# Row loads two steps ahead, overlapped keys, and POOL filling the rows of the first node steps in a four-layer graph network

## Chip, core and metric

One core of a Trainium2 chip. Its engines run separate instruction streams joined by semaphores: TensorE (PE), VectorE (DVE), ScalarE (ACT), GpSimd (POOL) and SyncE (SP, which here only issues DMAs). The metric is the device time of one execution in microseconds (us); lower is better.

## The reference

The input is a graph of 6250 nodes with 64 features each and 200000 edges sorted by destination. Four layers follow each other, each as `x = layernorm(x + layer(x))`:

```python
x = _layernorm(x + _L0_gnn_ref(x, src, dst, L0_W, L0_b))      # [x | mean of x[src] over edges] @ W.T + b
x = _layernorm(x + _L1_gnn_ref(x, edge_weight, src, dst))     # mean of x and two weighted, normalized propagations
x = _layernorm(x + _L2_gnn_ref(x, edge_weight1, src, dst, W1, b1, W2, b2))
x = _layernorm(x + _L3_gnn_ref(x, edge_index, ...))           # two SAGE convolutions, 64 -> 128 -> 64, relu between

def _L2_gnn_ref(h, e, src, dst, W1, b1, W2, b2):              # an MLP for every edge, summed at its destination
    x = jnp.concatenate([h[src], h[dst], e], axis=1)
    m = jax.nn.relu(x @ W1 + b1) @ W2 + b2
    return jax.ops.segment_sum(m, dst, num_segments=h.shape[0])
```

## The kernel before

Nodes stand as 50 blocks of 125, and node work goes by groups of five blocks, ten groups. Each engine's stream is written out by hand in the order in which it runs; nothing reorders it later. Nearly every line sits in a function of one engine's block, and a semaphore count is all that ties two engines.

The stages in order of time are these. Up to 218 us the edges are prepared, and POOL gathers the rows of packed edges by node (L923). In the **keys** (218 to 302 us, `keys`, DVE; `turn_keys`, PE) ten chunks of five blocks are handled: DVE marks unused places of a chunk (L1887, L1890) and signals PE; PE turns the chunk into PSUM (L1298); DVE splits the turned weights into three bf16 parts (L1898 to L1906) and signals that the PSUM is free. PSUM has two buffers for this, and two chunks share a semaphore of the gathers. Meanwhile POOL splits `xcur` into bf16 parts (L570 to L578, `parts_rdy`), which PE needs from the second block of the next stage on.

In the **build** (305 to 1188 us) PE makes two dense matrices from one-hots that DVE makes (L1928 to L1935), edge counts and edge weights, 50 blocks by 6250 columns; ACT evacuates them (L1054) and SP stores them to DRAM. Beside it PE already multiplies the counts with the rows of x for L0 (L1306), and DVE reduces each block's sums into `sums0` (L1941, `dense_used`).

Then come **L0's node steps**, one for each group: DVE fills `cat` with the scaled sums and a copy of the group's rows (`to_cat`, L2006, L2007), PE turns `cat` (L1421), ACT copies the turned rows to `catT` (L1085), PE multiplies them with W (L1440), and DVE finishes the group: residual sum (L2063), mean, variance (L2051), the square root on ACT (L1076), and the new rows (L2055). Ahead of the first step DVE makes the tables of a later sort (`sort_tables`, L2156 to L2168), splits the e values into three bf16 parts (L570 to L578 on `edge_room`), and adds the bias to all of x (L2353).

**L1A and L1B** (1289 to 2205 us) are two passes over the dense weights: SP loads the matrix by blocks of 3.1 MB (L696), PE multiplies (L1381), and in between DVE and PE sort the edges of 30 of the 50 blocks within each block (the `PE_BLOCKS`), writing them to `sorted_edges` and `sorted_slots`.

**L2** (2205 to about 3395 us) goes over the edges in 60 steps, six for a group. A group has two blocks whose edges POOL gathers from a table in DRAM (L943, eleven indirect DMAs of 128 rows a step, into a ring of four message buffers) and three whose sorted edges PE handles by one-hots: two steps of 25 slots to a block, 128 edges to a slot. For these SP loads two rows of keys broadcast over 125 partitions into the tiles that DVE then turns into one-hots in place (`load_unit`, L792, 781 KB each; the e values at L794; the slot keys of a block at L788). The tiles have three buffers (HRING); the slot keys have two. DVE's loop `edges_dve` makes, in the step c, the row one-hots of step c+1 (`unit_hots`, L2285), the slot one-hots of step c (`unit_slot_hots`, L2296), those of POOL's edges (L2317), and adds the table's part to the arrived messages (`arrive`, L2324). `hot` (L2303) makes the destination one-hots of POOL's blocks. PE expands the edges (L1591, L1594), ACT applies the relu (L1181), PE collects (L1562).

SP loads step u after these waits: DVE has made the row one-hots of step u-2, PE is done with step u-3, and, where u begins a block, DVE has made the first slot one-hot of the block's forerunner's last step:

```python
if u >= 2:
    sp.wait_ge(unit_hot, u - 1)
if u >= HRING:
    sp.wait_ge(unit_ps, SUB_AT[u - HRING + 1])
...
        if b:
            sp.wait_ge(unit_slots, LAST_SUB[b - 1] - (NPP // SUB - 1) + 1)
```

**L3A and L3B** follow to 3897 us, dense passes over the counts. The change does not touch them.

## Time and profile before

| what | value |
|---|---|
| median of three runs | 3897.06 us (3891.34 to 3904.34) |
| the profiled execution's own time | 3898.39 us |
| its span in the trace | 3896.6 us |
| mean granted clock of PE | 0.904 |
| busy: PE, DVE, ACT, POOL | 3131.5, 2246.7, 1009.4, 1048.2 us |
| stage 218 to 300: PE, DVE, POOL busy | 34.95, 39.09, 63.00 us of 82 |
| stage 300 to 1200 | 863.05, 612.00, 72.00 us of 900 |
| stage 1200 to 1290 | 35.52, 60.88, 0.00 us of 90 |
| stage 1290 to 1745 | 404.16, 321.20, 0.00 us of 455 |

The busy time of an engine is a mean over stages that have different limits. In the build PE is busy nearly throughout; in the keys, in L0's node steps and in L2 no engine is, and there the waits tell more than the shares. A wait is put down to the engine that signalled last.

### The profile page before, as it was taken

The page shows a single profiled execution, that of the slowest core. Times are in us where ns is not written, and L with a number is a line of the kernel's source. Part 1 is how long each engine was busy: PE and PEld are TensorE (multiplying, and loading weights), DVE is VectorE, ACT ScalarE, POOL GpSimd, SP SyncE. Part 2 cuts the span into 40 slices and gives each one's busy share as a digit, 9 for nine tenths or more (in the row PEclk, how much of TensorE's full clock was granted, in tenths as well). Part 3 has the DMA queues.
Part 4 walks back from the last instruction along what each step waited for, and adds up shares of the span by engine and source line. Part 5 has one row for each costly group of instructions (what it writes and reads, how often), then busy time and mean ns, then how long its engine had stood idle before and what let it go on. Part 6 is the DMA issues. An engine that isn't in the chain of part 4 may idle for free.

```text
span 3896.6 us, 127249 instructions
## 1 busy us (share of the span) xinstructions
PE 3131.5 (80%) x56384; PEld 2959.3 (76%) x56384; DVE 2246.7 (58%) x3169; ACT 1009.4 (26%) x2184; POOL 1048.2 (27%) x932
## 2 busy tenths in 40 slices
PE   0758999999994789888888566767777767799898
PEld 0758999999994788888888566666666666798898
DVE  8956677676675677667777544455454455511122
ACT  0006777777771000000000011211211211100000
POOL 5577000000000000000000376666666666201100
PEclk9978999999996899999999788888888888899999
DMA  4315777777775699988888444444444444488797
GB/s 123 101 37 187 280 284 285 265 283 267 276 278 203 258 398 400 365 356 342 347 356 346 162 126 133 120 120 118 127 121 131 125 118 120 142 323 302 262 381 317
DMA packets 285691, 904.35 MB, mean 232 GB/s; under 512 B 97945, under 2 KB 162703, under 8 KB 256851
## 3 DMA queue, kind: packets, MB, share of 16 engines
q1 hardware_dynamic: 235802, 857.37, 57.1%
q0 software_dynamic: 35520, 36.44, 6.1%
q8 instruction: 420, 6.88, 0.7%
q10 hardware_dynamic: 13832, 2.70, 0.4%
q14 instruction: 117, 0.95, 0.1%
HBM read 644.17 MB, written 252.83 MB: 230 GB/s over the span
## 4 chain that ended last, share of the span: by engine, by line
PE 43%; DMA 20%; DVE 16%; issue 13%; DVEq 3%; SPq 2%; ACT 1%; POOLq 1%; POOL 0%; ACTq 0%
DMA stream<-sorted_edges 13%; PE ps L1333 13%; PE ps L1381 7%; PE ps L1306 5%; PE ps L1376 5%; DMA stream<-a_weights 4%; PE ps L1484 3%; PE ps L1562 2%; DVE operand_room L2218 2%; DMA a_counts<-stream 1%; PE ps L1591 1%; PE ps L1259 1%; PE ps L1594 1%; DVE operand_room L2235 1%; DMA node_room<-sorted_edges 1%
## 5 line engine op out<-in xcount | busy, mean ns | idle before, releaser
L943 POOL DMA_INDIRECT stream<-table,stream x660 | 756.4, 1146 | 2202.1 <-DMA stream<-dst_run 1814.2
L1333 PE MATMUL ps<-operand_room 64*128 64x50 bf16 (+1 forms) x18750 | 635.5, 221 | 24.6 <-DVE operand_room L1935 15.8
L1333 PEld LDWEIGHTS ps<-operand_room 64*128 64x128 bf16 x18750 | 613.3, 163 | 50.8 <-issue 12.6
L1381 PE MATMUL ps<-stream,node_room 125*64 125x125 f32 x10000 | 575.7, 276 | 47.7 <-DMA stream<-a_weights 40.5
L1381 PEld LDWEIGHTS ps<-stream,node_room 125*64 125x64 f32 x10000 | 553.7, 140 | 57.7 <-DMA stream<-a_weights 45.5
L1054 ACT CAST stream<-ps 128x500 bf16<-128x500 f32 (+2 forms) x700 | 431.4, 633 | 203.8 <-PE ps L1333 162.9
L1562 PE MATMUL ps<-node_room 128*64 128x125 f32 x2400 | 246.6, 319 | 275.0 <-DVE node_room L2296 199.9
L1054 ACT COPY stream<-ps 128x500 f32<-128x500 f32 (+2 forms) x700 | 422.4, 620 | 0.0
L1562 PEld LDWEIGHTS ps<-node_room 128*64 128x64 f32 x2400 | 180.9, 159 | 291.1 <-DVE node_room L2296 203.8
L1376 PE MATMUL ps<-operand_room,stream 125*125 125x192 bf16 x3750 | 322.0, 248 | 4.4 <-POOLq L579 4.4
L1181 ACT ACTIVATE node_room<-ps 128x320 f32<-128x320 f32 x300 | 131.4, 438 | 740.7 <-PE ps L1594 738.7
L1376 PEld LDWEIGHTS ps<-operand_room,stream 125*125 125x125 bf16 x3750 | 317.0, 138 | 4.6 <-POOLq L579 4.6
L2285 DVE TENSOR_SCALAR stream<-stream,node_f 125x3200 bf16<-125x3200 bf16 x40 | 43.1, 1078 | 458.9 <-DMA stream<-sorted_edges 458.9
L1935 DVE TENSOR_TENSOR operand_room<-operand_room,node_room 128x2400 bf16<-128x2400 bf16 x200 | 280.1, 1401 | 0.0
L1928 DVE TENSOR_TENSOR operand_room<-high_iota,node_room 128x800 bf16<-128x800 bf16 x200 | 115.0, 575 | 266.4 <-PE ps L1333 266.4
L1306 PE MATMUL ps<-edge_room,stream 125*125 125x192 bf16 x2500 | 254.4, 254 | 0.5 <-ACT stream L1054 0.5
L1931 DVE TENSOR_TENSOR operand_room<-low_iota,operand_room 128x2000 bf16<-128x2000 bf16 x200 | 238.8, 1194 | 0.0
L1591 PE MATMUL ps<-operand_room,stream 125*128 125x64 bf16 x3000 | 222.8, 203 | 8.3 <-DVEq L2286 8.3
L1306 PEld LDWEIGHTS ps<-edge_room,stream 125*125 125x125 bf16 x2500 | 216.6, 139 | 7.5 <-ACT stream L1054 0.7
L1594 PE MATMUL ps<-edge_room,stream 128*128 128x64 bf16 x3000 | 220.6, 202 | 0.0
L1484 PE MATMUL ps<-operand_room 128*125 128x128 bf16 x1980 | 152.2, 241 | 70.5 <-DVEq L2243 70.5
L1591 PEld LDWEIGHTS ps<-operand_room,stream 125*128 125x128 bf16 x3000 | 171.1, 104 | 47.7 <-issue 47.7
(292 smaller groups left out, 4199.1 us busy)
## 6 DMA issues: line engine op xcount, KB each, us to landing
stream<-a_weights SPq DMA_DIRECT2D x100, 3125.0 KB, 14.2
a_weights<-stream SPq DMA_DIRECT2D x500, 312.5 KB
stream<-a_counts SPq DMA_DIRECT2D x100, 1562.5 KB, 9.0
a_counts<-stream SPq DMA_DIRECT2D x500, 156.2 KB
stream<-sorted_edges SPq DMA_DIRECT2D x80, 781.2 KB
node_room<-sorted_edges SPq DMA_DIRECT2D x40, 781.2 KB
stream<-dst_run SPq DMA_DIRECT2D x20, 1031.2 KB
stream<-table,stream POOLq DMA_INDIRECT x660
```

Of the source, the lines that this page charges most:

```text
L943: pool.indirect_dma_start(emsg[s][:, t, :], None, tables[L2][:, :], bass.IndirectOffsetOnAxis(src_t[j % 3][:, at:at + 1], 0))\
L1054: ins = act.copy(place, psum)
L1306: ins = pe.matmul(ps_low[jj % 2][0:Q, :], h_of[0:Q, h, :], parts[L0][h // PART][0:Q, h % PART, :], start=h == 0, stop=h == NPP - 1)
L1333: ins = pe.matmul(out if step == 0 else out[:, 1:2], low[s][rows_a, :, t], planes[s][rows_a, t // TI, what, :, t % TI], start=step == 0, s ...
L1376: ins = pe.matmul(ps_sum[SUM_BANK[MATRIX[k]][b]][0:Q, 0:3 * D], a[0:Q, h, :], parts[k][h // PART][0:Q, h % PART, :], start=h == 0, stop=h ...
L1381: ins = pe.matmul(ps_sum[SUM_BANK[MATRIX[k]][b]][half:half + D, 0:Q], tab_in_of(k)[0:Q, h, :], a[0:Q, h, :], start=h < 2, stop=h >= NPP - 2)
L1484: ins = pe.matmul(ps_half, half_vals[:, t // 2, :, :, t % 2].rearrange("p i s -> p (i s)"), hot_rank[:, t // 2, :, t % 2], start=t == 0, s ...
L1562: return pe.matmul(sums[half * D:(half + 1) * D, m * Q:(m + 1) * Q], rows_of, hots, start=first, stop=last)
L1591: pe.matmul(ps_unit[w % URING][:, m * D:(m + 1) * D], hot_p[c % HRING][0:Q, some], pparts[0:Q, lo + m, v * D:(v + 1) * D], start=v == 0, s ...
L1594: ins = pe.matmul(ps_unit[w % URING][:, m * D:(m + 1) * D], hot_q[c % HRING][:, some], qparts[:, PE_BLOCKS[b], v * D:(v + 1) * D], start=F ...
L1931: v.tensor_tensor(low[s][:, 0:Q, :], low_iota[:, 0:Q, :], lo_key[:, at].unsqueeze(1).to_broadcast([P, Q, BT]), ALU.is_equal)
L1935: v.tensor_tensor(planes[s][:, :, 1:4], planes[s][:, :, 0:1].to_broadcast(shape), w_key[:, at_w].unsqueeze(3).to_broadcast(shape), ALU.mul ...
```

## The change

It has four parts. **Loads of L2**: the slot keys get a third buffer, SP's waits for row one-hots and slot one-hots go, and each of the three row buffers has a semaphore of its own that counts its loads; DVE's row one-hots of step c+1 move to behind `arrive(c)`. **Keys**: marking and splitting become two functions, a chunk is marked before the one ahead of it is split, and PSUM is signalled free after the second of five split operations. **Tables**: `sort_tables` moves from before L0's node steps to the start of L1A, its split of the e values to the end of group 1 of L1A, and SP's store of the split values from behind the first group's loads of L1A to behind the fourth's. **POOL**: a new function `first_cats` adds the bias and fills `cat` in L0's node steps; DVE's addition and `to_cat` go there.

```diff
-        slot_key = [in_room(stream, room((NPP + 1) // 2), NPP, BF16) for _ in range(2)]
+        slot_key = [in_room(stream, room((NPP + 1) // 2), NPP, BF16) for _ in range(3)]
...
-        slot_in = sem("slot_in")
-        unit_in = [sem(f"unit_in{s}") for s in range(2)]
+        unit_in = [sem(f"unit_in{s}") for s in range(HRING)]
...
-                if u >= 2:
-                    sp.wait_ge(unit_hot, u - 1)
                 if u >= HRING:
                     sp.wait_ge(unit_ps, SUB_AT[u - HRING + 1])
...
-                        if b:
-                            sp.wait_ge(unit_slots, LAST_SUB[b - 1] - (NPP // SUB - 1) + 1)
-                        sp.dma_start(slot_key[b % 2], slots_d[b]).then_inc(slot_in, 16)
+                        sp.dma_start(slot_key[b % 3], slots_d[b]).then_inc(unit_in[u % HRING], 16)
...
-                            if k == L1A:
-                                store_e()
                             load_sort(first // 2 * 3 + 2)
                             for g in range(1, GROUPS):
                                 load_a(k, g)
+                                if k == L1A and g == 3:
+                                    store_e()
...
+            def first_cats():
+
+                pool.wait_ge(dense_used, NPP)
+                for g in range(GROUPS):
+                    pool.tensor_tensor(grp(keep, g), grp(xcur, g), row_bc(ROW_B0), ALU.add)
+                    if g:
+                        pool.wait_ge(turned, g)
+                    pool.tensor_tensor(cat[0:Q, :, D:2 * D], grp(sums0, g), per_node(dinv, g), ALU.mult)
+                    pool.tensor_copy(cat[0:Q, :, 0:D], grp(xcur, g))
+                    pool.drain()
+                    pool.sem_inc(cat_rdy, 1)
...
+                for c in range(KCH + 1):
+                    if c < KCH:
+                        mark_far(c)
+                    if c:
+                        split_weights(c - 1)
...
-                v.wait_ge(e_moved, 16)
-                split(v, [e_pieces[:, i, :] for i in range(3)], e_all[:, :], e_all[:, :], e_split)
                 v.wait_ge(tables_rdy, 4)
...
+                    if k == L1A and g == 1:
+                        v.wait_ge(e_moved, 16)
+                        split(v, [e_pieces[:, i, :] for i in range(3)], e_all[:, :], e_all[:, :], e_split)
...
-                    if 0 <= c + 1 < NCH:
-                        unit_hots(c + 1)
                     if 0 <= c + 1 < NCH:
                         local_keys(c + 1)
...
                         arrive(c)
+                    if 0 <= c + 1 < NCH:
+                        unit_hots(c + 1)
...
-                    sort_tables()
-
-                v.tensor_tensor(keep[0:Q], xcur[0:Q], row_bc(ROW_B0, NPP), ALU.add)
...
-                        elif k == L0:
-                            for ahead in (0, 1) if g == 0 else (g + 1,) if g + 1 < GROUPS else ():
-                                to_cat(k, ahead, mode)
-                        else:
+                        elif k != L0:
                             take_sums(k, g, mode)
```

The order of the instructions shows it at three places. On SP, in L2, the loads of two steps before (slot keys L788, rows L792, e values L794):

```order
L792 DMA stream<-sorted_edges 125x3200 [waits sorted_out1,unit_ps,unit_hot]
L792 DMA stream<-sorted_edges 125x3200
L794 DMA stream<-sorted_edges 3x3200
L727 TENSOR_LOAD bstart_i
L727 ISA x2
L762 REGISTER_ALU [waits q_done,hot_rdy]
L762 DMA stream<-dst_run 125x4224
L764 DMA stream<-e_rows 3x4224
L788 DMA stream<-sorted_slots 128x50 [waits unit_slots,unit_ps,unit_hot]
L792 DMA stream<-sorted_edges 125x3200 [waits sorted_out0]
L792 DMA stream<-sorted_edges 125x3200
L794 DMA stream<-sorted_edges 3x3200
```

and the same loads now (L780, L784, L786):

```order
L784 DMA stream<-sorted_edges 125x3200 [waits sorted_out1,unit_ps]
L784 DMA stream<-sorted_edges 125x3200
L786 DMA stream<-sorted_edges 3x3200
L723 TENSOR_LOAD bstart_i
L723 ISA x2
L758 REGISTER_ALU [waits q_done,hot_rdy]
L758 DMA stream<-dst_run 125x4224
L760 DMA stream<-e_rows 3x4224
L780 DMA stream<-sorted_slots 128x50 [waits unit_ps]
L784 DMA stream<-sorted_edges 125x3200 [waits sorted_out0]
L784 DMA stream<-sorted_edges 125x3200
L786 DMA stream<-sorted_edges 3x3200
```

The order of the loads is the same; the waits on `unit_hot` and `unit_slots` are gone, that on `unit_ps` (PE) stays.

On DVE, in L2, a step before (L2285 row one-hots, L2296 slot one-hots, L2317 those of POOL's edges, L2324 the arrival):

```order
L2303 TENSOR_SCALAR stream<-stream,node_f 125x4224 [waits bc_in]
L2285 TENSOR_SCALAR node_room<-node_room,node_f 125x3200 [waits unit_in0]
L2285 TENSOR_SCALAR node_room<-node_room,next_of 125x3200
L2296 TENSOR_TENSOR node_room<-slot_f,stream 128x625 [waits unit_done,slot_in] x4
L2296 TENSOR_TENSOR cat<-slot_f,stream 128x625 [waits unit_done,slot_in]
L2317 TENSOR_TENSOR stream<-slot_f,stream 128x1375 [waits s_done]
L2324 TENSOR_TENSOR stream<-stream 128x704 [waits q_used,got3]
L2285 TENSOR_SCALAR stream<-stream,node_f 125x3200 [waits unit_in1]
L2285 TENSOR_SCALAR stream<-stream,next_of 125x3200
```

and now (L2297, L2307, L2328, L2335 are the same four):

```order
L2314 TENSOR_SCALAR stream<-stream,node_f 125x4224 [waits bc_in]
L2307 TENSOR_TENSOR node_room<-slot_f,stream 128x625 [waits unit_done] x4
L2307 TENSOR_TENSOR cat<-slot_f,stream 128x625 [waits unit_done]
L2328 TENSOR_TENSOR stream<-slot_f,stream 128x1375 [waits s_done]
L2335 TENSOR_TENSOR stream<-stream 128x704 [waits q_used,got3]
L2297 TENSOR_SCALAR node_room<-node_room,node_f 125x3200 [waits unit_in2]
L2297 TENSOR_SCALAR node_room<-node_room,next_of 125x3200
```

The pair of row one-hots stood ahead of the slot one-hots and now stands behind the arrival, with a semaphore for each buffer.

On DVE, from the last sums of the build (L1941) into L0's first node step before; L2353 is the bias, L2006 and L2007 the fill of `cat`, L2063 the start of the finish:

```order
L2160 MEMSET operand_room 128x50
L2161 MEMSET operand_room 128x1
L2162 MEMSET operand_room 128x1
L2164 MEMSET operand_room 128x1 x2
L2166 MEMSET operand_room 128x3 x2
L2168 MEMSET low_iota 128x50
L2353 TENSOR_TENSOR node_room<-xcur,rows 125x3200
L2006 TENSOR_TENSOR cat<-node_room,dinv 125x5x64
L2007 COPY cat<-xcur 125x5x64
L2006 TENSOR_TENSOR cat<-node_room,dinv 125x5x64 [waits turned]
L2007 COPY cat<-xcur 125x5x64
L2063 TENSOR_TENSOR r<-ps,node_room 125x320 [waits prod]
```

and now, from the last sums (L1952) on; L2074 is the start of the finish:

```order
L1952 TENSOR_REDUCE node_room<-ps 125x64 [waits dense_done] x2
L2074 TENSOR_TENSOR r<-ps,node_room 125x320 [waits prod]
L2054 TENSOR_REDUCE stat<-r 125x5
L2056 TENSOR_SCALAR stat<-stat 125x5
L2058 TENSOR_TENSOR r<-r,stat 125x320
L2060 TENSOR_TENSOR sq<-r 125x320
L2062 TENSOR_REDUCE var<-sq 125x5
L2064 RECIPROCAL stat<-std 125x5 [waits std_rdy]
L2066 TENSOR_TENSOR xcur<-r,stat 125x320
L2074 TENSOR_TENSOR r<-ps,node_room 125x320 [waits prod]
```

The tables, the bias and the fills are gone from this place of DVE, and the split of e above them. On POOL stands now, ahead of the gathers of L2 (L943 bias, L946 and L947 the fill):

```order
L943 TENSOR_TENSOR node_room<-xcur,rows 125x320 [waits dense_used]
L946 TENSOR_TENSOR cat<-node_room,dinv 125x5x64
L947 COPY cat<-xcur 125x5x64
L943 TENSOR_TENSOR node_room<-xcur,rows 125x320
L946 TENSOR_TENSOR cat<-node_room,dinv 125x5x64 [waits turned]
L947 COPY cat<-xcur 125x5x64
```

## Rows read from the trace of the kernel before

**Rows 1.** windows of the core, L2: us, then busy (count) by engine, clock, DMA, GB/s

```profile
2205.00:3345.00 1140.00, 810.71 (x14720) 722.99 (x14721) 556.69 (x681) 214.33 (x428) 752.59 (x656) 0.84 0.43 124
```

**Rows 2.** waits in L2, engine line <- releaser: us, times, longest

```profile
DVE stream L2285 <- DMA stream<-sorted_edges: 442.7, 38, 18.6
POOL stream L943 <- PE ps L1562: 196.8, 37, 13.5
```

**Rows 3.** waits of SP's queue in L2, the same columns

```profile
SPq L787 <- DVE node_room L2296: 555.9, 28, 26.6
SPq L789 <- PE ps L1594: 103.9, 20, 6.6
```

**Rows 4.** chain that ended last, two issue pieces: start, us, what

```profile
2361.11 8.71 issue
...
3176.93 8.74 issue
```

**Rows 5.** DMA queues, 2361 to 2479: packets, MB, share of 16 engines

```profile
q1 hardware_dynamic: 2884, 12.02, 26.2%
```

**Rows 6.** DMA queues, 2838.7 to 2903, the same columns

```profile
q1 hardware_dynamic: 1631, 7.60, 29.5%
```

**Rows 7.** groups of instructions, the gathers: busy, mean ns, idle and releasers

```profile
L943 POOL DMA_INDIRECT stream<-table,stream x660 | 756.4, 1146 | 2202.1 <-DMA stream<-dst_run 1814.2 <-PE ps L1562 198.6 <-issue 189.3
```

**Rows 8.** timeline, three gathers of POOL: start us, us, instruction [idle <-releaser]

```profile
214.17 1.57 POOL L923 DMA_INDIRECT stream<-packed,node_at  x1 [0.30 <-issue]
...
220.62 1.21 POOL L923 DMA_INDIRECT stream<-packed,node_at  x1 [0.30 <-issue]
...
2252.99 1.94 POOL L943 DMA_INDIRECT stream<-table,stream  x1 [0.30 <-issue]
```

**Rows 9.** timeline of DVE in the keys, first, sixth and last chunk

```profile
227.99 0.49 DVE L1898 CAST node_room<-ps 128x320 bf16<-128x320 f32 x1 [3.55 <-PE ps L1298]
...
229.62 0.49 DVE L1904 TENSOR_TENSOR stream<-stream,node_room 128x320 f32<-128x320 f32 x1
...
268.26 1.02 DVE L1904 TENSOR_TENSOR stream<-stream,node_room 128x320 f32<-128x320 f32 x1
...
299.52 0.49 DVE L1898 CAST node_room<-ps 128x320 bf16<-128x320 f32 x1 [3.50 <-PE ps L1298]
```

**Rows 10.** timeline of POOL, the last gather and the last splits

```profile
250.20 1.21 POOL L923 DMA_INDIRECT node_room<-packed,node_at  x1 [0.30 <-issue]
...
291.00 0.80 POOL L576 TENSOR_TENSOR total<-total,edge_room 125x320 f32<-125x320 f32 x1
291.93 0.45 POOL L578 CAST edge_room<-total 125x320 bf16<-125x320 f32 x1
```

**Rows 11.** timeline of PE, first matmuls of block 1

```profile
320.29 3.27 PE L1333 MATMUL ps<-operand_room 64*128 64x100 bf16 x96 [0.70 <-DVE operand_room L1935]
```

**Rows 12.** timeline of DVE around L0's node steps

```profile
1187.72 0.36 DVE L1941 TENSOR_REDUCE node_room<-ps 125x64 f32<-125x192 f32 x1 [4.50 <-PE ps L1306]
1204.19 0.98 DVE L570 CAST edge_room<-edge_room 128x1564 bf16<-128x1564 f32 x1 [16.12 <-DMA edge_room<-e_run]
...
1223.16 0.49 DVE L2063 TENSOR_TENSOR r<-ps,node_room 125x320 f32<-125x320 f32 x1 [2.25 <-PE ps L1440]
...
1284.16 0.49 DVE L2063 TENSOR_TENSOR r<-ps,node_room 125x320 f32<-125x320 f32 x1 [1.66 <-PE ps L1440]
```

**Rows 13.** timeline of PE in L0's node steps, turn and product

```profile
1218.72 1.27 PE L1421 MATMUL ps<-ident_pad,cat 125*128 125x125 f32 x5 [31.04 <-DVEq L2013]
...
1227.17 2.36 PE L1440 MATMUL ps<-w0T,catT 128*125 128x64 f32 x10 [3.00 <-ACT catT L1085]
```

**Rows 14.** timeline of ScalarE in the second node step

```profile
1226.25 0.30 ACT L1076 ACTIVATE std<-var,eps 125x5 f32<-125x5 f32 x1 [4.24 <-DVE var L2051]
1226.45 0.67 ACT L1085 COPY catT<-ps 128x625 f32<-128x625 f32 x1
```

**Rows 15.** timeline of DVE, first wait in L1A's sort

```profile
1297.10 0.38 DVE L2215 TENSOR_REDUCE operand_room<-ps 128x50 bf16<-128x100 f32 x1 [4.10 <-PE ps L1474]
```

More of the change, by code:

```diff
@@ L110, in build_program @@
                        for b, lo, hi in spans for h in range(2) if lo < (h + 1) * HALF and hi > h * HALF])
-    PIECE_AT = [sum(len(now) for now in PIECES[:c]) for c in range(NCH + 1)]
+    LOADS = [sum(3 + (h == 0 and lo == 0) for b, h, lo, hi in now) for now in PIECES]
     UNIT = max(sum(hi - lo for b, lo, hi in now) for now in SUBS)
@@ L596, in pieces_out @@
             return moves
-        LAST_SUB = [max(SUB_AT[c] + n for c in range(NCH) for n, now in enumerate(SUBS[c]) if now[0] == b)
-                    for b in range(NPE)]
         def turn_of(k, mode):
@@ L966, in run @@
                     fixed_tables()
+                    first_cats()
                     gather_runs()
@@ L1879, in keys, with mark_far @@
             def keys():
-                for c in range(KCH):
+                def mark_far(c):
                     if c % KG == 0:
                         v.wait_ge(node_in[c // KG], 16 * KG * KC)
-                    js = slice(c * KC, (c + 1) * KC)
                     found = node_rows[c].rearrange("p (j t v) -> p j t v", j=KC, v=3)[0:Q, :, :, 0]
@@ L1999, in to_cat @@
             def to_cat(k, g, mode):
-                tot = grp(sums0, g) if k == L0 and mode == "linear" else total[g % 2][0:Q]
+                tot = total[g % 2][0:Q]
                 if k in WITH_CAT and k != L1B:
@@ L2280, in unit_hots @@
                 def unit_hots(u):
-                    v.wait_ge(unit_in[u % 2], 48 * sum(len(PIECES[m]) for m in range(u % 2, u + 1, 2)))
+                    v.wait_ge(unit_in[u % HRING], 16 * sum(LOADS[m] for m in range(u % HRING, u + 1, HRING)))
                     some = slice(0, sum(hi - lo for b, lo, hi in SUBS[u]) * P)
@@ L2350, in run @@
                     one_hot()
-                    sort_tables()
-                v.tensor_tensor(keep[0:Q], xcur[0:Q], row_bc(ROW_B0, NPP), ALU.add)
-                v.drain()
+                if mode == "gather":
+                    v.tensor_tensor(keep[0:Q], xcur[0:Q], row_bc(ROW_B0, NPP), ALU.add)
+                    v.drain()
                 for k in range(PASSES):
                     if mode == "linear" and k in (L1A, L1B):
+                        if k == L1A:
+                            sort_tables()
                         if k == L1B:
```

13 lines of the change are left out of this document (6 added, 7 removed).

## The prediction

> **What bounds the kernel now.** I read the busy shares by stage first, then the waits of the edge stage (L2), then the queue of SP, then single instructions of the keys and of L0's node steps. The reader should see that L2 holds 1140 us of the span in which no engine is full: PE 811 us, DVE 557, POOL 753 [rows 1]. There DVE waits 443 us at L2285, where it makes the one-hots, for the row loads from `sorted_edges`, and POOL waits 197 us at L943 for PE to hand back a message buffer [rows 2]. The loads in turn wait on SP: 556 us in 28 waits at L787 for the slot one-hots of DVE (L2296), 104 us at L789 for PE [rows 3]. So two engines wait for each other in a ring: load u, of which every even one begins a new block, is not issued before DVE has made a slot one-hot of step u-2, and in DVE's order that stands behind the row one-hots of step u-1, which need load u-1 landed. At an even step, therefore, no load is ever ahead of the one in flight. Six steps (one group of five blocks) are one period: the chain has eight long "issue" pieces, one a period, the first of them at 2361.11 and the last at 3176.93 [rows 4], so a period is 815.8 / 7 = 116.5 us, 19.4 us a step, and there are ten. The sum below stands against the profiled execution's own 3898.4 us (span 3896.6); the median of the runs shown is 1.3 us less.
>
> **L2: loads two steps ahead.** What goes is SP's wait for the slots and for the one-hots of step u-2; with three slot-key buffers and a semaphore for each of the three row buffers, load u waits only for PE to have finished step u-3. The bytes stay. In a period SP's queue moves 12.02 MB [rows 5]; in a stretch where loads stood in the queue without a gap it moved 7.60 MB in 64.3 us [rows 6], that is 118 KB/us with the ramps at both ends. At 118 the period would be 101.7 us. POOL has its own floor: 66 gathers of 1.146 us and 189.3 / 660 = 0.287 us of issue each [rows 7], 94.6 us a period. PE's work is 811 / 60 = 13.5 us a step and DVE's 9.3 [rows 1], 81 and 56 a period. So the queue and POOL are late next, close together, and the queue is later. I take 101 us a period: 15.5 us less, ten times, -155 us. The ends: POOL's floor gives -219; if the two near bounds get in each other's way by 5 us a period, 106 us and -105. DVE's own order changes too: the row one-hots of c+1 move from ahead of the local keys and slot one-hots of c to behind the adding of arrived messages of step c. Queued behind them are now only the finish of the group and the next step; PE needs them a step later, and a step (16.8 us) is longer than DVE's work in it.
>
> The Trainium skill, page "DMA: Bandwidth & Descriptors", section "Why a DMA increments its semaphore by 16 and not by 1", says that a hardware-queued transfer uses the largest count up to 16 that divides its slowest dimension, and the lowest-numbered engines; for 125 partitions that is five, the same five for each load. The trace agrees: the packed stretch shows 29.5% of 16 engines, 4.7 of them. By the page two loads ahead cannot pass 7.60 MB / 64.3 us x 5 / 4.72 = 125 KB/us, a gain of 203 us at most; the forecast does without it.
>
> **Keys: the chunks overlapped.** Ten chunks go in series: DVE splits, marks the next, then waits about 3.5 us for PE; the first split is at 227.99, the last at 299.52 [rows 9], 7.9 us apart. With the mark one chunk ahead, DVE and PE overlap, some 4 to 4.6 us a chunk. But the chunks wait for gathered rows, two chunks to a semaphore, and the last gather is issued at 250.20 + 1.21 [rows 10]; the earlier chunks are then done, and two more take mark, PE, split and split in turn (1.2 + 3.5 + 3.5 + 3.5, with some 2.5 us for landing): the keys end near 266 instead of 302. Block 1 of the build started 20.8 us after the last split began, at 320.29 [rows 9, 11]; shifted, 284 to 287. What is late then is POOL: block 1 also needs the pieces of xcur that POOL splits until 291.93 + 0.45 [rows 10]. Start at 292.5 would give -28. POOL's 41 us of splitting now lie beside a DVE that no longer idles half of the time, so I take 10% on them, -24. The bounds: none, -28; with POOL slowed as its gathers are beside a full DVE (1.57 against 1.21 us [rows 8], 12 us on 41), -16. The build behind it is PE work without a gap, so this passes through.
>
> **L0's node steps.** After the last sum (1187.72 + 0.36) DVE waits 16.1 us for the e values to land, splits them at 1204.19, makes the sort's tables, adds the bias to all nodes and fills `cat` [rows 12]; PE turns it at 1218.72 [rows 13]. All of this leaves the path: POOL adds the bias for one group, scales the sums and copies xcur. By POOL's own rows of this shape (0.80 for an addition, 0.45 for a copy [rows 10]) that is 0.80 + 0.80 + 0.45 and some 0.5 of drain and signals: first turn near 1190.7, -28 us. The nine cycles behind it go from 1223.16 to 1284.16 [rows 12], 61 us, and here I cost the edit at nothing although DVE loses an operation pair in each: the ring does not run through DVE's fill. The finish of a group reaches its variance, ScalarE takes the root (1226.25, released by DVE's var), only then, by its order, copies the next group's turned rows (1226.45, 0.67 us) [rows 14], PE's product waits 3.00 us for that copy and takes 2.36 [rows 13], and the next finish follows: 3.1 + 0.2 + 0.7 + 2.4 = 6.4 us. The order on ScalarE is not changed. What is new is POOL's fill, 2.05 us a group, just beside the first half of that finish. During the keys one DVE subtraction took 1.02 us beside POOL's splits and 0.49 before them [rows 9], so I charge a quarter of the fill, 0.5 us a cycle, 4.5 in all: -24. Bounds: no slowdown -28; the whole fill added to each cycle, 18.5, -9.
>
> On this the Trainium skill, page "SBUF — State Buffer", section "Who interferes with whom", is harsher: a DVE instruction with two SBUF inputs and a GpSimd instruction that reads SBUF exclude each other for the whole instruction. If every fill fell on such an instruction the term were -9 and the total 3711; the 1.02 us row is one such doubling, but the casts of the same chunk hardly grew, so I stay with the quarter.
>
> **L1A.** The tables and the split of e move there. The tables stand ahead of the first block's sort, and DVE had 4.10 us of waiting there for PE's L1474 [rows 15], which covers them. The split stands at the end of group 1, in a stretch where the loads of `a_weights` set the pace; SP's store of the pieces moves behind the fourth group's loads and meets no new wait. I take +2 us; the bounds are 0 and, with tables and split (no more than the 14.5 us between 1204.19 and 1218.72) beyond that cover, +10.
>
> **Sum:** 3898.4 - 155 - 24 - 24 + 2 = 3697, and against the median 3696.
>
> **Rivals.** (1) *Gathers slow down.* POOL's gathers took 1.57 us beside a full DVE and 1.21 beside an idle one [rows 8]. DVE's share in L2 rises from 49 to 57% (557 of 985), by these rows +0.03 us, 96.5 us a period, still under the queue. But if its work now falls on the gathers, say 1.40 us, a period is 66 x 1.687 = 111.3: -52, and the total 3800. Chance 0.11. (2) *The wait only moves.* Load u then waits at L789 for PE, whose last unit is held by the late one-hots; the 104 us there grow by what L787 loses, L2 gains nothing, and the change brings 46: 3851. Against it: PE needs 13.5 us of a step of 19.4. Chance 0.05. (3) *POOL alone sets the pace*, because loads side by side go faster than 118 KB/us: -219, 3633. Chance 0.06; the packed stretch, with loads in the queue behind each other, is evidence against. (4) *Slower than before.* The row one-hots now stand behind the adding of messages, which waits for POOL's gathers. Should the gathers run like the longest (1.94 us at 2252.99 [rows 8]), a step is 11 x 2.23 = 24.5 us, and with the one-hots behind it PE cannot run ahead: +304 - 46, 4156. It decides from a gather of 1.55 us on, where a period is 121 us and eats the 46. Chance 0.04; those long gathers are rare, the mean is 1.146.
>
> **How the numbers follow.** The forecast has 0.72, its own range 3650 to 3745 (L2 from -195 to -110, the rest by a few us). The last 0.02 is for a change that does not come through, its loads still held by something else, with the gains elsewhere given back to POOL's contention. The range for 8 in 10 reaches from near rival 3 to short of rival 1: 3640 to 3775. About 0.3%, 12 us, is what a measurement of this kernel can tell from no change. Rivals 1 to 3 and the forecast are all faster: 0.94; same 0.02; slower 0.04.
>
> **What would show it.** Right: a period of about 101 us; L787's wait on DVE gone from SP; DVE's wait for row loads down from 443 us to below 300; POOL's mean gather under 1.2 us. Keys end near 266 and PE then waits before block 1 for POOL's pieces. The first turn comes 2.6 us after the last sum, and the cycles stay at 6.4 to 7.3 us, with ScalarE's copy still behind the root; a cycle of 4 to 5 us would prove the ring of L0 wrong. Wrong: a wait of SP on PE of several hundred us, a mean gather of 1.4 us, DVE standing at the adding of messages, or a new wait of PE at group 1 of L1A.

## The result: 3.4% faster, two thirds of the forecast

The changed kernel takes 3767.0 us (median of eight runs, 3744.89 to 3785.87) against 3901.88 us for the kernel before. The ratio is 0.9655, 95% interval 0.9628 to 0.9682, or 135 us less; 201 us less were forecast against the median then shown. The time lies inside the stated range near its upper end, and above the forecast's own range of 3650 to 3745 us.

The profiled execution of the changed kernel took 3782.6 us, with a span of 3780.8 us, 115.8 less than the 3896.6 of before. It is longer than the median of the eight, so the terms below are those of this execution. Four marks divide the loss and gain by stage: the last sum of the build, the last finish of L0, ScalarE's copy of the last block of L1B, and DVE's last arrival in L2 (3380.99 before, 3263.16 after).

| stage | before, us | after, us | change | forecast |
|---|---|---|---|---|
| start to last sum of the build | 1187.7 | 1171.4 | -16.3 | -24 |
| to the last finish of L0 | 96.4 | 76.4 | -20.1 | -24 |
| to the last block of L1B | 893.1 | 903.7 | +10.5 | +2 |
| to the last arrival in L2 | 1203.7 | 1111.8 | -91.9 | -155 |
| to the end | 515.6 | 517.6 | +2.0 | 0 |

**L2 after.** First the stage as a window (columns as in [rows 1]), then the waits of the engines and of SP's queue that answer to [rows 2, 3]:

```profile
2165.00:3230.00 1065.00, 779.27 (x14759) 695.78 (x14759) 575.71 (x703) 216.18 (x434) 760.95 (x647) 0.84 0.45 133
```

```profile
DVE stream L2297 <- DMA stream<-sorted_edges: 295.3, 31, 17.9
POOL stream L935 <- PE ps L1567: 96.0, 11, 16.8
DVE node_room L2297 <- DMA node_room<-sorted_edges: 29.9, 11, 6.1
```

```profile
SPq L784 <- PE ps L1599: 91.3, 13, 10.5
SPq L780 <- PE ps L1599: 57.3, 18, 9.2
```

The wait of SP for DVE's slot one-hots, 556 us before, is gone, as meant. POOL's wait fell from 197 to 96 us. DVE's wait for the row loads fell from 443 to 295 us on the row that the prediction named, just under its sign of 300; with the loads into the other buffer (`node_room`, 102 us before) it is 544 before and still 325 now. SP's waits are short now, 149 us on PE. So the loads are issued early and still land late: the queue itself is full. From 2400 to 3100 its packets leave no gap of 0.3 us, where 700 us of before (2500 to 3200) have 15 such gaps, 79 us in all. Its bytes and share of 16 engines over these 700 us, and the gathers' queue beside it, were these (q1 answers to [rows 5, 6]):

```profile
q1 hardware_dynamic: 18647, 77.88, 29.5%
q0 software_dynamic: 13609, 13.97, 16.3%
```

77.88 MB in 700 us is 111.3 KB/us, at 29.5% of 16 engines, 4.72 engines. That is the share of the packed stretch of before [rows 6], but with 6% fewer bytes a us. The period, from DVE's arrival of step 6 to that of step 54, eight periods later,

```profile
2315.72 0.88 DVE L2335 TENSOR_TENSOR stream<-stream 128x704 f32<-128x704 f32 x1
...
3190.08 0.88 DVE L2335 TENSOR_TENSOR stream<-stream 128x704 f32<-128x704 f32 x1
```

is 874.4 / 8 = 109.3 us, where 101 was forecast and 116.5 was before [rows 4]. POOL's gathers hardly grew:

```profile
L935 POOL DMA_INDIRECT stream<-table,stream x660 | 775.1, 1174 | 1236.5 <-DMA stream<-dst_run 942.9 <-issue 197.5 <-PE ps L1567 96.0
```

1.174 us each, 197.5 / 660 = 0.30 us of issue: 66 x 1.474 = 97.3 us a period, below the queue's 109.

**The keys after.** The last chunk on DVE; POOL's pieces beside DVE's one-hots and at their end; PE's first matmuls of block 1:

```profile
264.66 0.49 DVE L1904 CAST node_room<-ps 128x320 bf16<-128x320 f32 x1 [0.50 <-PE ps L1303]
```

```profile
269.50 1.56 POOL L575 TENSOR_TENSOR total<-total,edge_room 125x320 f32<-125x320 f32 x1
271.19 1.44 POOL L577 CAST edge_room<-total 125x320 bf16<-125x320 f32 x1
...
303.65 0.45 POOL L577 CAST edge_room<-total 125x320 bf16<-125x320 f32 x1
```

```profile
304.21 3.28 PE L1338 MATMUL ps<-operand_room 64*128 64x100 bf16 x96 [15.06 <-POOLq L578]
```

The last split begins at 264.66 instead of 299.52 [rows 9]. POOL's subtraction takes 1.56 us and its cast 1.44 beside DVE's one-hots, where they took 0.80 and 0.45 [rows 10], and the last piece is ready at 304.10 instead of 292.38: its splits begin 1.1 us later and take 51.5 us instead of 41.0. PE waits 15.06 us for it and starts block 1 at 304.21 instead of 320.29 [rows 11].

**L0 after.** DVE's last sum, the first finish, two operations of that finish, and the last finish, beside POOL's fill:

```profile
1171.40 0.36 DVE L1952 TENSOR_REDUCE node_room<-ps 125x64 f32<-125x192 f32 x1 [4.51 <-PE ps L1311]
...
1179.33 0.49 DVE L2074 TENSOR_TENSOR r<-ps,node_room 125x320 f32<-125x320 f32 x1 [7.57 <-PE ps L1445]
...
1180.51 0.66 DVE L2056 TENSOR_SCALAR stat<-stat 125x5 f32<-125x5 f32 x1
...
1181.95 0.99 DVE L2060 TENSOR_TENSOR sq<-r 125x320 f32<-125x320 f32 x1
...
1247.75 0.49 DVE L2074 TENSOR_TENSOR r<-ps,node_room 125x320 f32<-125x320 f32 x1 [1.67 <-PE ps L1445]
```

```profile
1180.42 0.72 POOL L946 TENSOR_TENSOR cat<-node_room,dinv 125x320 f32<-125x320 f32 x1 [2.03 <-PE ps L1426]
1181.08 0.45 POOL L947 COPY cat<-xcur 125x320 f32<-125x320 f32 x1
1181.71 0.88 POOL L943 TENSOR_TENSOR node_room<-xcur,rows 125x320 f32<-125x320 f32 x1 [0.18 <-issue]
```

From the last sum to the first finish it takes 7.9 us instead of 35.4 [rows 12]: -27.5. The nine cycles take 68.4 us instead of 61.0. An operation of 0.17 us takes 0.66, and a multiplication of 0.49 us takes 0.99, just while POOL's fill and bias of 1180.42 to 1182.59 run. The ring through ScalarE that the prediction named is there, with PE waiting for the copy in every cycle. Six of the nine cycles got longer by 1.1 us (7.5 instead of 6.4), and the mean is 0.8.

**L1A after.** ScalarE's copy of the first block of L1A, of block 25, and of the last block of L1B, before and then after, the end of DVE's split of e, and a matmul of PE in the sort, with PE's waits for the sort beside this stretch, before (1361 to 1490) and after (1325 to 1460):

```profile
1296.20 0.27 ACT L1141 COPY hidT<-ps 128x125 f32<-128x125 f32 x1 [8.66 <-PE ps L1381]
...
1504.41 0.27 ACT L1141 COPY hidT<-ps 128x125 f32<-128x125 f32 x1 [11.60 <-PE ps L1394]
...
2177.30 0.27 ACT L1141 COPY hidT<-ps 128x125 f32<-128x125 f32 x1 [5.08 <-PE ps L1381]
```

```profile
1260.03 0.27 ACT L1146 COPY hidT<-ps 128x125 f32<-128x125 f32 x1 [8.89 <-PE ps L1386]
...
1479.97 0.27 ACT L1146 COPY hidT<-ps 128x125 f32<-128x125 f32 x1 [10.87 <-PE ps L1399]
...
2151.41 0.27 ACT L1146 COPY hidT<-ps 128x125 f32<-128x125 f32 x1 [5.08 <-PE ps L1386]
```

```profile
1337.75 0.97 DVE L577 CAST edge_room<-edge_room 128x1564 bf16<-128x1564 f32 x1
```

```profile
1361.18 3.79 PE L1489 MATMUL ps<-operand_room 128*125 128x128 bf16 x33 [5.18 <-DVEq L2252]
```

```profile
PE ps L1484 <- DVEq L2243: 4.1, 3, 1.9
```

```profile
PE ps L1489 <- DVEq L2252: 11.5, 5, 5.2
```

L1A starts 36.2 us ahead of before; by block 25 the lead is 24.4, and it then stays within 2 us. The loss lies in the stretch where DVE splits e (it ends at 1338.7) and, later, SP stores it. PE waits 5.18 us at 1361.18 for DVE's sort, and 7.4 us more than before in all. A part of the loss is TensorE's clock: from 1340 to 1480 the granted clock is 0.93, in the same stretch of before (1376 to 1504) 0.99, and nearly the same matmuls (1933 and 1929) keep PE busy 119.4 us instead of 112.6. From 1360 to 1372, around the end of that wait, it is 0.77, partly at the lower of its two levels, 1.2 GHz.

### The profile page after: what moved, and what is told of

It reads as the page before. It is cut to its first block, busy times and chain, and to the rows that moved or that the text cites. A ratio compares the mean times of both kernels' runs of the same rounds, so it can differ in the third digit from the quotient of the medians.

```text
span 3780.8 us, 126933 instructions
## 1 busy us (share of the span) xinstructions
PE 3092.3 (82%) x56384; PEld 2925.7 (77%) x56384; DVE 2255.3 (60%) x3148; ACT 1009.5 (27%) x2184; POOL 1096.3 (29%) x962
## 4 chain that ended last, share of the span: by engine, by line
issue 31%; PE 24%; DMA 18%; DVE 13%; POOL 6%; SPq 3%; DVEq 2%; POOLq 2%; ACT 0%; ACTq 0%
DMA stream<-sorted_edges 14%; PE ps L1386 7%; PE ps L1381 6%; DMA stream<-a_weights 4%; PE ps L1489 3%; PE ps L1567 2%; SPq L784 2%; POOL wend L908 2%; POOL stream L935 2%; DVE operand_room L2227 2%; POOL stream L915 2%; PE ps L1596 1%; PE ps L1599 1%; DVE operand_room L2244 1%; PE ps L1562 1%
## 5 line engine op out<-in xcount | busy, mean ns | idle before, releaser
L935 POOL DMA_INDIRECT stream<-table,stream x660 | 775.1, 1174 | 1236.5 <-DMA stream<-dst_run 942.9
L1596 PE MATMUL ps<-operand_room,stream 125*128 125x64 bf16 x3000 | 214.2, 200 | 207.6 <-DVEq L2298 207.6
L1939 DVE TENSOR_TENSOR operand_room<-high_iota,node_room 128x800 bf16<-128x800 bf16 x200 | 116.5, 582 | 278.2 <-PE ps L1338 278.1
L943 POOL TENSOR_TENSOR node_room<-xcur,rows 125x320 f32<-125x320 f32 x10 | 8.8, 875 | 775.0 <-DVE node_room L1952 772.5
L2297 DVE TENSOR_SCALAR stream<-stream,node_f 125x3200 bf16<-125x3200 bf16 x40 | 42.9, 1072 | 302.4 <-DMA stream<-sorted_edges 301.3
L1489 PEld LDWEIGHTS ps<-operand_room 128*125 128x125 bf16 x1980 | 146.7, 158 | 85.9 <-DVEq L2252 83.3
```

The lines of the kernel that those rows point to most:

```text
L935: pool.indirect_dma_start(emsg[s][:, t, :], None, tables[L2][:, :], bass.IndirectOffsetOnAxis(src_t[j % 3][:, at:at + 1], 0))\
L1489: ins = pe.matmul(ps_half, half_vals[:, t // 2, :, :, t % 2].rearrange("p i s -> p (i s)"), hot_rank[:, t // 2, :, t % 2], start=t == 0, s ...
L1596: pe.matmul(ps_unit[w % URING][:, m * D:(m + 1) * D], hot_p[c % HRING][0:Q, some], pparts[0:Q, lo + m, v * D:(v + 1) * D], start=v == 0, s ...
```

## Experiments

**Theory 1**: in L2 the queue of the row loads is the limit now, because its loads use five DMA engines, and it moves fewer bytes a us than in the packed stretches of before. **Theory 2**: the new order on DVE, or POOL and PE in the ring, set the period, and the queue only follows. For L0, the keys and L1A the theory is that POOL and DVE slow each other, and that DVE's sort has no room for the split. All periods below are counted as above, from the arrival of step 6 to that of step 54.

### The part on L2 alone

The kernel before with the hunks on `slot_key`, `unit_in`, SP's waits and the place of `unit_hots`, and nothing else.

> The kernel before with the part on L2 alone (loads without the waits on DVE, three slot-key buffers, row one-hots behind the arrival). Theory 1: in L2 the queue of SP is the limit, full without a gap, and its rate, 109 to 112 KB/us in the trace of after, sets a period of 107 to 109 us instead of 116.5: L2 loses 75 to 95 us and the kernel stands at 3795 to 3825 us, with L1A, L0 and the keys as before. Theory 2, the forecast's own size: the period is 101 us without the other parts, which disturb it in after by something they leave behind: 3735 to 3755 us.

Measured: 3795.66 us, ratio 0.9732 (0.9703 to 0.9760), 102 us less than before; period 107.7 us. Theory 1's size: the part on L2 misses its forecast by itself, no other part spoils it. The three other parts together are then worth about 0.8% or 30 us, as the stages say (-16.3 - 20.1 + 10.5 = -26). L1A here takes 207.9 us from the first block to block 25, as before (208.2; 219.9 in after), so its loss is not this part's.

### Row loads over 16 engines

```diff
-LOADS = [sum(3 + (h == 0 and lo == 0) ...
+LOADS = [sum(5 + (h == 0 and lo == 0) ...
...
-    sp.dma_start(tile[u % HRING][0:Q, place]..., rows_of(b, h)[i, lo:hi, :].partition_broadcast(Q))
+    for p0, p1 in ((0, 112), (112, Q)):
+        sp.dma_start(tile[u % HRING][p0:p1, place]..., rows_of(b, h)[i, lo:hi, :].partition_broadcast(p1 - p0))
```

> After, with each row load of L2 issued as two, partitions 0 to 111 and 112 to 124, so that the first can spread over 16 DMA engines and not five. Theory 1 (the queue's five engines are the limit): the rate of the row queue rises well above 118 KB/us, the queue shows gaps, DVE's wait for row loads (325 us) falls below 100 us, and the period falls to POOL's or below 100 us: 70 to 110 us less than after, 3655 to 3700 us. Theory 2 (the order of the engines sets the period, the queue only follows): period 107 to 109 us, 3750 to 3785 us as after. Rival 3 of mine: the gathers, now sharing all 16 engines with the loads, become longer than 1.3 us in the mean, and the gain stays under 40 us.

Measured: 3690.45 us, ratio 0.9465 (0.9440 to 0.9490); period 99.3 us. Its row queue over 600 us, DVE's waits in L2, and the gathers:

```profile
q1 hardware_dynamic: 18984, 71.81, 43.6%
```

```profile
DVE stream L2336 <- DMA stream<-table,stream: 229.8, 47, 13.6
DVE stream L2298 <- DMA stream<-sorted_edges: 12.2, 2, 10.6
```

```profile
L936 POOL DMA_INDIRECT stream<-table,stream x660 | 797.1, 1208 | 1144.1 <-DMA stream<-dst_run 943.3 <-issue 200.8
```

The queue now uses 43.6% of 16 engines, seven in the mean, where five would be 31.25%. DVE's wait for rows fell from 325 to 12 us, and in its place stands the wait of the arrival, L2336, for POOL's gathers, 230 us. 66 x (1.208 + 200.8 / 660) = 99.8 us: POOL is the limit. What this edit changed is the partition count of a load, 112 and 13 instead of 125, with the same bytes, and it brought 77 us. The Trainium skill, page "DMA: Bandwidth & Descriptors", section "Why a DMA increments its semaphore by 16 and not by 1", states that a transfer runs on the largest number of engines up to 16 that divides its slowest dimension, which is 16 for 112 partitions and five for 125. The trace agrees, 43.6% against 29.5% of 16 engines. Theory 2 falls for L2, and so does my rival of long gathers: they grew from 1.174 to 1.208 us, and the gain was 77.

### Fewer gathers

```diff
-                    for t in range(CHUNK):
+                    for t in range(CHUNK if c < MSGS else 6):
...
-                    v.wait_ge(got[c % MSGS], 16 * CHUNK * (c // MSGS + 1))
+                    v.wait_ge(got[c % MSGS], 16 * (CHUNK + 6 * (c // MSGS)))
```

> After, with POOL gathering in L2 only six of eleven tiles a step from the fifth step on (the other messages are left out, old ones stand in their place). Theory 1a, the gathers take the row queue's rate by their packets on the same engines: the queue stays without a gap and its rate rises from 111 to 118 KB/us or more, period 100 to 103 us, 50 to 70 us less than after. Theory 1b, the rate is the queue's own whatever the gathers do: 109 to 112 KB/us and 107 to 109 us a period, 3750 to 3785 us. Theory 2, POOL or the order is the limit: gaps in the queue, and a period well under 100 us.

The kernel leaves out five of eleven gathers a step, from the fifth step on. Measured: 3731.93 us (one run), period 101.8 us. Both queues over 650 us:

```profile
q1 hardware_dynamic: 18492, 76.96, 30.6%
q0 software_dynamic: 7488, 7.68, 8.1%
```

The time is 51 us under the profiled execution of after and 35 under its median. 76.96 / 650 = 118.4 KB/us, at 30.6% of 16 engines: 1a. The row queue moves 6% more than in after. The size is uncertain, as the rate differs from run to run: over the same 700 us it was 109.8 to 114.9 KB/us in seven runs with all gathers, and their periods 105.2 to 109.3 us. But this is not the whole cause of the fall from 118 to 111. Gathers moved 13.97 / 700 = 20.0 KB/us in after, and 19.4 in the packed stretch of [rows 6] (1.25 MB in 64.3 us), nearly the same, and there the rows went at 118. What else slows a queue that is never empty wasn't found. The trace says only where it shows: a packet of 6400 bytes took 0.264 us in the mean in after, 0.253 in the packed stretch and 0.257 here. Why is open.

### Row one-hots at their old place

```diff
+                    if 0 <= c + 1 < NCH:
+                        unit_hots(c + 1)
                     if 0 <= c + 1 < NCH:
                         local_keys(c + 1)
...
                         arrive(c)
-                    if 0 <= c + 1 < NCH:
-                        unit_hots(c + 1)
```

> After, with the row one-hots of step c+1 back at their old place on DVE, ahead of the local keys and slot one-hots of step c. Theory 1 (queue the limit, order of DVE without price): 3745 to 3790 us, period 107 to 110 us. Theory 2 (the order on DVE matters): the slot one-hots again wait for the load of the next step, PE stands, and the period goes back to 112 us or more, 40 us or more above after.

Measured: 3792.76 us (one run); period 107.4 us. The period says that the order on DVE has no price in the steady state, as the prediction had it. SP's waits on PE rose from 149 to 505 us, and the queue still moved 111 KB/us without a gap. The time stands 3 us above the upper end expected; one run of a kernel whose runs spread over 41 us does not decide on that. But the order has a price once, where L2 begins. In the old order the slot one-hots of step 0 stand behind the row one-hots of step 1, so DVE waits for that load before it adds the first messages; in before:

```profile
2252.79 1.05 DVE L2285 TENSOR_SCALAR stream<-stream,node_f 125x3200 bf16<-125x3200 bf16 x1 [18.59 <-DMA stream<-sorted_edges]
...
2260.03 0.89 DVE L2324 TENSOR_TENSOR stream<-stream 128x704 f32<-128x704 f32 x1
```

From the last block of L1B to this first arrival it takes 82.7 us before, 85.6 here, and 59.9 in after (2211.27). Part of that comes back by the end: to the last arrival it takes 1119.4 us here, and 1104 to 1108 in the three runs of the new order with a period of 107.7 or 107.8 us. So the move of the one-hots gained some 11 to 15 us, and none of it in the period.

### Wider loads without the change

The kernel before, waits and order untouched, with the same 112 and 13 partitions (and 80 instead of 48 counts a piece).

> The kernel before, its waits and order as they are, with each row load issued as partitions 0 to 111 and 112 to 124. Theory 1 (in before each even load is issued late and then takes its full time on five engines, so a shorter load shortens the ring by what it saves): the period falls from 116.5 to about 100 us, POOL's pace, and most of the gain of L2 comes without loads two steps ahead: 3720 to 3770 us. Theory 2 (in before the waits of SP on DVE set the period and not the time of a load): the period stays above 110 us, 3840 us or more.

Measured: 3722.74 us (one run), 186 us less than the 3908.61 of before beside it; period 98.4 us. The long wait of SP on DVE is still there:

```profile
SPq L787 <- DVE node_room L2297: 433.8, 28, 24.8
```

434 us of it remain and no longer set the period, since a load that is issued late lands soon enough for POOL's pace. Theory 1: before, the ring's length was the load's length. A short load alone reaches POOL's pace, 66 x (1.197 + 200.3 / 660) = 99.0 us; an early one alone stops at the five engines, at 109.3. With both, the period is 99.3 us, no shorter than with the short load alone.

### POOL's fill after the variance

```diff
                     if g:
                         pool.wait_ge(turned, g)
+                    if g >= 2:
+                        pool.wait_ge(var_rdy, g - 1)
```

> After, with POOL waiting in L0's node steps for the variance of the group being finished before it fills the next rows, so that the fill lies beside PE's product and not beside DVE's finish. Theory 1 (the fill takes SBUF reads from DVE's finish, cycles 7.5 us instead of 6.4): DVE's three slowed operations go back to 0.17, 0.49 and 0.49 us, the cycle to 6.4 us, first to last finish 61 to 62 us instead of 68.4. Theory 2 (the slower operations come from something else, such as the stores of the build still running): cycles stay at 7.5 us. In the whole about 7 us less than after, within what one run can tell.

Measured: 3748.9 us (one run). One finish on DVE, and POOL's fill that now begins behind it:

```profile
1183.87 0.49 DVE L2076 TENSOR_TENSOR r<-ps,node_room 125x320 f32<-125x320 f32 x1 [2.14 <-PE ps L1447]
...
1185.05 0.17 DVE L2058 TENSOR_SCALAR stat<-stat 125x5 f32<-125x5 f32 x1
1185.29 0.49 DVE L2060 TENSOR_TENSOR r<-r,stat 125x320 f32<-125x320 f32 x1
1185.86 0.49 DVE L2062 TENSOR_TENSOR sq<-r 125x320 f32<-125x320 f32 x1
...
1190.27 0.49 DVE L2076 TENSOR_TENSOR r<-ps,node_room 125x320 f32<-125x320 f32 x1 [2.14 <-PE ps L1447]
```

```profile
1187.06 0.72 POOL L948 TENSOR_TENSOR cat<-node_room,dinv 125x320 f32<-125x320 f32 x1 [3.98 <-DVE var L2064]
```

The operations are back at 0.17, 0.49 and 0.49 us, the cycle at 1190.27 - 1183.87 = 6.40 us, first to last finish 60.5 us. Theory 1, and 8 us. The rest by which this run lies below after is L2's, whose period was 105.2 us in it; no other edit of this run bears on L2.

### The split of e on POOL

```diff
-                    if k == L1A and g == 1:
-                        v.wait_ge(e_moved, 16)
-                        split(v, ...)
...
                     first_cats()
+                    pool.wait_ge(e_moved, 16)
+                    split(pool, ...)
```

> After, with the split of e on POOL behind its fills of L0, instead of on DVE at the end of group 1 of L1A. Theory 1 (DVE's sort sets L1A's pace there, so 6.9 us of split on it come back as wait of PE): L1A starts as in after, 36 us ahead of before, and keeps 30 us or more of that to its end, where after keeps 25. Theory 2 (the store of the split values among the matrix loads costs the time): the lead still falls to 25 to 27 us, at blocks 19 to 24 where the store lands. Price that may come with it: POOL's split slows DVE's sort in the first blocks by 1 to 4 us.

Measured: 3792.79 us (one run). The lead at block 25 is 1504.41 - 1473.04 = 31.4 us, at the end of L1B 29.3, just short of the 30 expected: of the 11.7 us that the lead shrank by in after, 7.3 are back (212.7 us from first block to block 25 against 219.9). But L0's cycles went from 68.4 to 73.5 us. POOL's split ran beside the two finishes ahead of the last; POOL's subtraction and DVE's operation beside it were:

```profile
1233.89 3.19 POOL L571 TENSOR_TENSOR edge_room<-edge_room 128x1564 f32<-128x1564 f32 x1
```

```profile
1235.27 2.16 DVE L2068 TENSOR_TENSOR xcur<-r,stat 125x320 f32<-125x320 f32 x1
```

A DVE multiplication of 0.49 us took 2.16 and ended at 1237.43, just after POOL's subtraction (1237.08): it stood until that was through, and not for a quarter of it, as I had charged. The Trainium skill, page "SBUF — State Buffer", section "Who interferes with whom", states that a DVE instruction with two SBUF inputs contends with a GpSimd instruction that reads SBUF, and that the ports which the two share are an exclusive lock. The trace agrees: of the 2.16 us, 1.81 lie beside the subtraction.

### The store of e later

```diff
-                                if k == L1A and g == 3:
+                                if k == L1A and g == GROUPS - 2:
                                     store_e()
```

> After, with the store of the split e values behind the loads of group 8 of L1A instead of group 3. From the first block of L1A to the 26th (block 25) before takes 208 us, after 220, the kernel with POOL's split 213. Theory 1 (DVE's split costs 7 to 8 of the 12 us, the store among the matrix loads the rest): 215 to 217 us here, and the 3 to 4 us come back near the end of L1A. Theory 2 (the store costs nothing, the split all): 219 to 221 us.

Measured: 3772.26 us (one run); 1473.16 - 1259.94 = 213.2 us to block 25, and the lead at the end of L1B is still 33.0 us. Both theories missed: moving the store brings 6.7 us, and nothing comes back later. Moving the split brought 7.3. Together they would be more than the 11.7 lost, so each of the two hides part of the other; which is the cause by itself is not settled. In both runs the granted clock of this stretch (1340 to 1473) is 0.95, between the 0.93 of after and the 0.99 of before, so either edit also gives back some of the clock.

### Quarter by quarter

```diff
-                    if jj == 1:
-                        pe.wait_ge(parts_rdy, KCH)
...
+                        if start and jj == 1:
+                            pe.wait_ge(parts_rdy, -(-PORTIONS[n // BT][1] // KC))
                         low_dense(jj - 1, *PORTIONS[n // BT])
```

> After, with PE waiting before each quarter of the product beside block 1 only for the pieces that this quarter reads, not for all ten groups of pieces before the block. Theory 1 (POOL's splits, slowed beside DVE, hold block 1): block 1 starts near 290 us instead of 304, its quarters wait 0 to 2 us, and the last sum of the build comes 11 to 14 us earlier. Theory 2 (DVE's one-hots, slowed by POOL too, are the limit there): block 1 starts near 290, but the last sum comes less than 6 us earlier.

Measured: 3765.63 us (one run). Block 1 on PE:

```profile
291.22 3.31 PE L1338 MATMUL ps<-operand_room 64*128 64x100 bf16 x96 [1.87 <-DVE operand_room L1946]
294.46 2.34 PE L1311 MATMUL ps<-edge_room,stream 125*125 125x192 bf16 x13
```

Block 1 starts at 291.22, waiting on DVE and no more on POOL, and the build's last sum stands at 1156.98 instead of 1171.40, 14.4 us earlier. Theory 1: POOL's pieces had held it.

### Together

The 16-engine loads, the variance wait, POOL's split and the quarters, in three versions. The second makes the split wait for the last variance of L0; the third also stores e late.

> Rows over 16 engines, POOL's fill behind the variance, the split of e on POOL, and the quarters' waits, together. By the parts: 3690 less 7, 7 and 12: 3660 to 3670 us. Should the parts hide each other, 3675 to 3690. L2's period stays at 99 us, POOL's own work (66 gathers of 1.21 + 0.30 us), in both.

Measured: 3674.06 us, ratio 0.9413 (0.9389 to 0.9437); period 98.1 us. That is between the two sums: L0's cycles took 64.7 us, with POOL's split beside them, and of the 26 us hoped for beyond the wider loads 16 came.

> As the combined version, but POOL's split of e waits for the last variance of L0, so that it lies beside the first block of L1A and no longer beside DVE's finishes of L0. L0's cycles back to 60 to 62 us from first to last finish (64.7 there), L2 unchanged: 3664 to 3673 us. If DVE's sort in L1A's first block pays for it instead: 3672 to 3680 us, as the version without that wait.

Measured: 3673.36 us, ratio 0.9411 (0.9391 to 0.9431); L0's nine cycles 60.5 us, as expected, and yet no faster as a whole: the upper range, in which L1A's first block pays for the split. From the last finish of L0 to ScalarE's copy of that block it takes 16.0 us, where the first version took 12.5, so 3.5 of the 4.2 us won in L0 are lost there. Behind it nothing changes: block 25 came 216.1 us after the first, and 216.9 in the first version.

> The combined version (rows over 16 engines, POOL's fill behind the variance, the quarters' waits, the split of e on POOL behind L0) with the store of the split values behind group 8 of L1A as well. Theory 1 (split and store each hide while the other is out of the way): nothing is left to gain, L1A and L1B from first to last block 886 to 888 us, 3670 to 3676 us. Theory 2 (each has a price of its own, 7 us for the store): L1A and L1B 880 to 882 us as before, 3664 to 3669 us.

Measured: 3674.2 us, ratio 0.9415 (0.9386 to 0.9443); L1A and L1B from first to last block 888 us. With the split on POOL the late store gains nothing: theory 1. All three beat both kernels, by some 94 us against the changed one; of these, 77 are the wider loads.

## The prediction, step by step

**The time.** The forecast missed its own range of 3650 to 3745, and each of the four terms came out less good than forecast, so none hid another. That 3767.0 lies in the stated range is due to its upper end, which was put short of rival 1 and not worked out from the sum; the profiled execution, 3782.6, lies above it.

**What bounds L2.** Right in kind. SP's wait on DVE went, the period fell, the queue was late next with POOL close behind it, and the order on DVE had no price in the period. Of the ring, the costly link was the load's length: with short loads alone, 434 us of SP's wait stayed and the period was 98.4. The step that failed is the rate: the period was worked out from 118 KB/us and more, of a stretch that I picked because it had no gap, and the queue moved 111.3 when it was full all the time. 12.0 MB at 111 is 108 us and not 101: -92 in the profiled execution (-102 for the whole kernel with the part alone) instead of -155. Of this, 23 us came before the first arrival, from the order on DVE, for which the sum had no term, and 11 to 15 of them last to the end of L2; behind the first arrival the stage lost 69. The lower bound for the term, -105 by two bounds getting in each other's way, was too narrow for this execution; in the run with a period of 105.2 us the stage lost 121. Part of the loss of rate comes from the gathers beside it, the rest is open. The limit was the number of engines, five, which I had named and left out of the sum as needless.

**The keys.** The chain of steps was right: keys to an end near 266, POOL's pieces late next. The term was mis-sized, -16 instead of -24: I put 10% on POOL's splits, and beside DVE's one-hots single operations took twice to three times as long, and the last piece came 12 us later in all. That was the bound, -16, which I had from the gathers' 1.57 against 1.21 us; that another operation's ratio met it so closely is in part chance.

**L0.** The start is right (-27.5 for -28), and so is the ring through ScalarE, which does not run through DVE's fill. The charge for contention was 0.5 us a cycle and is 0.8 in the mean, 1.1 in most: the cycles took +7.4, not +4.5, and the term is -20 instead of -24. In size the quarter of the fill was nearer than the whole of it (18.5), but a quarter of each is not what happens: some operations of the finish stand beside POOL's, and the others do not.

**L1A.** This step failed: +10.5 instead of +2, at its outer bound. The tables were covered, as I had it: from the last finish of L0 to the first block's copy it takes 12.3 us, and 12.0 before. I held the split to be covered where the loads set the pace, and the store to be only moved. Neither was free: PE's waits for DVE's sort grew from 4.1 to 11.5 us, the new wait that was named as a sign of being wrong, and moving either away brings about 7 us back. How the loss divides between the split, the store and the lower clock stays open.

**The rivals.** Slower gathers: no, 1.174 us where 1.40 was the condition. A wait that moves to PE: no, 149 us of short waits. Slower than before: no. POOL alone as the limit: not with this change, but it became true as soon as the loads were wide, at 98 to 99 us, not at the 94.6 that its durations of before gave.

## What to carry to other kernels

A load that is late can be issued earlier or be made shorter; look at the share of its queue first, since a queue at five engines' worth of sixteen gained more here from a partition count that spreads (186 us) than from depth (102 us). A rate read from a packed stretch is the best case: even the slowest such stretch of before that was read, 4.34 MB in 37.5 us, would have given 104 us a period and not 109, so leave a margin. Work moved to POOL is not free for DVE: place it where DVE waits, behind the operation that closes the ring.

## What the runs showed of the hardware that I had not expected

A DVE operation can stand until a POOL operation beside it ends: 0.49 us became 2.16 beside a POOL subtraction of 3.19 us. It goes the other way too: POOL's subtraction took 1.56 us instead of 0.80 beside DVE's one-hots. And a queue of row loads that was never empty moved 111 KB/us, where a packed stretch of before moved 118 at the same share of the engines. A longer wait ahead of the issue, 505 us instead of 149, did not slow such a queue.
